# Splitting a layer's weights directly at the layer's end, in place of in its middle with a way over DRAM

## The diff under test

The cuts in steps 4 to 9, `w_cut`, `w_parts` and the transfers to and from them go. At the end of a layer ScalarE rounds each piece of `w_raw` straight into `w_hi` once the last projection with the old piece is done, and GpSimd subtracts into `w_lo`: pieces 0 and 1 at the end of the engines' first step with the new layer's number, pieces 2 to 5 inside the next one. The next layer's raw weights are loaded when the split is through. TensorE waits for the split piece in place of the transfer. The scale tables are loaded doubled, so that VectorE's table product has no broadcast dimension.

```diff
@@ sync
-                sp.dma_start(scales[:, :, k, :], rep).then_inc(ld_tab, 16)
+                sp.dma_start(scales[:, :, 2 * k, :], rep).then_inc(ld_tab, 16)
+                sp.dma_start(scales[:, :, 2 * k + 1, :], rep).then_inc(ld_tab, 16)
...
-            def put_parts(L):
-                for i in range(6):
-                    sl = slice(WCOL[i], WCOL[i] + 512)
-                    sp.wait_ge(hi_cut, 6 * L + i + 1)
-                    if L > 0:
-                        sp.wait_ge(w_in[i], 32 * L)
-                    sp.dma_start(w_parts[0, i], w_cut[:].bitcast(F32)).then_inc(hi_put, 16)
-                    sp.wait_ge(lo_cut, 6 * L + i + 1)
-                    sp.dma_start(w_parts[1, i], w_raw[:, sl]).then_inc(lo_put, 16)
...
-            def get_parts(L):
-                for u in range(6):
-                    sl = slice(WCOL[u], WCOL[u] + 512)
-                    sp.wait_ge(qkv_mm, 6 * NTILE * L + 6 * NTILE - 5 + u)
-                    sp.dma_start(w_hi[:, sl].bitcast(F32), w_parts[0, u]).then_inc(w_in[u], 16)
-                    sp.dma_start(w_lo[:, sl].bitcast(F32), w_parts[1, u]).then_inc(w_in[u], 16)
+            for L in range(DEPTH - 1):
+                sp.wait_ge(whi_done, 6 * L + 6)
+                sp.wait_ge(wlo_done, 6 * L + 6)
+                sp.dma_start(w_raw[:], wqkv[L + 1]).then_inc(ld_wqkv, 16)
@@ gpsimd
-            def cut_lo_at(q, L, cut):
-                if cut and FIRST_CUT <= q < FIRST_CUT + 6:
-                    i = q - FIRST_CUT
-                    sl = slice(WCOL[i], WCOL[i] + 512)
-                    pool.wait_ge(hi_cut, 6 * L + i + 1)
-                    gps.tensor_tensor(w_raw[:, sl], w_raw[:, sl], w_cut[:].bitcast(F32), ALU.subtract).then_inc(lo_cut, 1)
+            def split_lo_at(q, d, L, i):
+                if opening(q, d - 1) and later(L):
+                    split_lo(L, i)
...
                 stationary_lo(k - 1, 0, local(q, 1))
+                split_lo_at(q, 2, L, 3)
                 rotary_sum(k - 2, 1, 2)
+                split_lo_at(q, 2, L, 2)
                 scale_qk(k - 2, 0, 0)
                 scale_qk(k - 2, 0, 1)
+                split_lo_at(q, 2, L, 4)
                 scale_qk(k - 2, 0, 2)
                 scale_qk(k - 2, 0, 3)
                 scale_qk(k - 2, 1, 0)
                 scale_qk(k - 2, 1, 1)
+                split_lo_at(q, 2, L, 5)
                 rotary_sum(k - 2, 1, 3)
...
                 rotary_sum(k - 1, 1, 0)
-                cut_lo_at(q, L, cut)
+                split_lo_at(q, 1, L, 0)
                 normalise(k - 2, 1)
                 rotary_sum(k - 1, 1, 1)
+                split_lo_at(q, 1, L, 1)
@@ tensor
-                    if L == 0:
-                        pe.wait_ge(whi_done, u + 1)
-                        pe.wait_ge(wlo_done, u + 1)
-                    else:
-                        pe.wait_ge(w_in[u], 32 * L)
+                    pe.wait_ge(whi_done, 6 * L + u + 1)
+                    pe.wait_ge(wlo_done, 6 * L + u + 1)
@@ scalar
-            def split_hi(i):
+            def split_hi(L, i, first=False):
                 if i == 0:
-                    act.wait_ge(ld_wqkv, 16)
+                    act.wait_ge(ld_wqkv, 16 * L + 16)
+                if not first:
+                    act.wait_ge(qkv_mm, 6 * NTILE * L - 5 + i)
                 sl = slice(WCOL[i], WCOL[i] + 512)
                 nc.scalar.copy(w_hi[:, sl], w_raw[:, sl]).then_inc(whi_done, 1)
-            def cut_hi_at(q, L, cut):
-                if cut and FIRST_CUT <= q < FIRST_CUT + 6:
-                    i = q - FIRST_CUT
-                    sl = slice(WCOL[i], WCOL[i] + 512)
-                    if i == 0:
-                        act.wait_ge(ld_wqkv, 16 * L + 32)
-                    if i > 0 or later(L):
-                        act.wait_ge(hi_put, 96 * L + 16 * i)
-                        act.wait_ge(lo_cut, 6 * L + i)
-                    nc.scalar.copy(w_cut[:], w_raw[:, sl]).then_inc(hi_cut, 1)
...
                 ffn_rstd(k - 5)
-                cut_hi_at(q, L, cut)
                 exponent(k - 3, 1)
...
                 square_qk(k - 2, 1, 2)
+                split_hi_at(q, 2, L, 2)
                 evacuate_v(k - 2, 0, 0)
                 evacuate_v(k - 2, 0, 1)
                 square_qk(k - 2, 1, 3)
+                split_hi_at(q, 2, L, 3)
...
                 evacuate_v(k - 2, 1, 0)
+                split_hi_at(q, 2, L, 4)
                 ffn_gelu(k - 5, 1, opening(q, 5), L)
                 evacuate_v(k - 2, 1, 1)
+                split_hi_at(q, 2, L, 5)
...
                 square_qk(k - 1, 1, 0)
+                split_hi_at(q, 1, L, 0)
                 square_qk(k - 1, 1, 1)
+                split_hi_at(q, 1, L, 1)
@@ vector
-                tt(four(tabs), four(rot_base),
-                   scales[:, L, :, :].unsqueeze(2).broadcast_to([128, 2, 2, DH]), ALU.mult).then_inc(tabs_ready, 1)
+                tt(tabs[:], rot_base[:], scales[:, L, :, :].rearrange("p a b -> p (a b)"),
+                   ALU.mult).then_inc(tabs_ready, 1)
```

More of the change, by code:

```diff
@@ L35 @@
 NEWTON = 9
-FIRST_CUT = 4
 PAIRS = DEPTH * NQUAD
@@ L111, in transformer_program @@
         rot_base = sb("rot_base", [128, 4 * DH])
-        scales = sb("scales", [128, DEPTH, 2, DH])
+        scales = sb("scales", [128, DEPTH, 4, DH])
         tabs = sb("tabs", [128, 4 * DH])
@@ L123, in transformer_program @@
         w_lo = sb("w_lo", [128, 3 * INNER], F32R)
-        w_cut = sb("w_cut", [128, 512], F32R)
-        w_parts = nc.dram_tensor("w_parts", (2, 6, 128, 512), F32, kind="Internal").ap()
         wo_s = sb("wo_s", [128, 8, 128])
@@ L234, in transformer_program @@
         wlo_done, tabs_ready, vec_ready = sem("wlo_done"), sem("tabs_ready"), sem("vec_ready")
-        hi_cut, lo_cut, hi_put, lo_put = sem("hi_cut"), sem("lo_cut"), sem("hi_put"), sem("lo_put")
-        w_in = [sem(f"w_in{u}") for u in range(6)]
         ld_bias, bias_mm, gain_ready, w1_ready = sem("ld_bias"), sem("bias_mm"), sem("gain_ready"), sem("w1_ready")
@@ L249, in mid @@
             return ap.unsqueeze(1).broadcast_to([ap.shape[0], n, ap.shape[1]])
-        def four(t):
-            return t[:].rearrange("p (k v n) -> p k v n", k=2, v=2)
         def g3(ap, n):
@@ L345, in _ @@
             sp.dma_start(w2_s[:], w2[0]).then_inc(ld_w2, 16)
-            def put_parts(L):
-                for i in range(6):
-                    sl = slice(WCOL[i], WCOL[i] + 512)
-                    sp.wait_ge(hi_cut, 6 * L + i + 1)
-                    if L > 0:
-                        sp.wait_ge(w_in[i], 32 * L)
-                    sp.dma_start(w_parts[0, i], w_cut[:].bitcast(F32)).then_inc(hi_put, 16)
-                    sp.wait_ge(lo_cut, 6 * L + i + 1)
-                    sp.dma_start(w_parts[1, i], w_raw[:, sl]).then_inc(lo_put, 16)
-                sp.wait_ge(hi_put, 96 * L + 96)
-                sp.wait_ge(lo_put, 96 * L + 96)
-            def get_parts(L):
-                for u in range(6):
-                    sl = slice(WCOL[u], WCOL[u] + 512)
-                    sp.wait_ge(qkv_mm, 6 * NTILE * L + 6 * NTILE - 5 + u)
-                    sp.dma_start(w_hi[:, sl].bitcast(F32), w_parts[0, u]).then_inc(w_in[u], 16)
-                    sp.dma_start(w_lo[:, sl].bitcast(F32), w_parts[1, u]).then_inc(w_in[u], 16)
-            def next_layer(L):
+            for L in range(DEPTH - 1):
+                sp.wait_ge(whi_done, 6 * L + 6)
+                sp.wait_ge(wlo_done, 6 * L + 6)
+                sp.dma_start(w_raw[:], wqkv[L + 1]).then_inc(ld_wqkv, 16)
                 sp.wait_ge(wo_mm, NQUAD * L + NQUAD)
@@ L376, in next_layer @@
                 sp.dma_start(w2_s[:], w2[L + 1]).then_inc(ld_w2, 16)
[L378 to L386, removed]
             ov = out.rearrange("(p t) d -> t p d", t=TOK)
@@ L458, in normalise_x1, with split_lo @@
                                   ALU.mult).then_inc(y_normed, 1)
-            def split_lo(i):
-                pool.wait_ge(whi_done, i + 1)
+            def split_lo(L, i):
+                pool.wait_ge(whi_done, 6 * L + i + 1)
                 sl = slice(WCOL[i], WCOL[i] + 512)
@@ L508, in normalise, with step @@
                                   ALU.mult).then_inc(pn_ready, 1)
-            def cut_lo_at(q, L, cut):
-                if cut and FIRST_CUT <= q < FIRST_CUT + 6:
-                    i = q - FIRST_CUT
-                    sl = slice(WCOL[i], WCOL[i] + 512)
-                    pool.wait_ge(hi_cut, 6 * L + i + 1)
-                    gps.tensor_tensor(w_raw[:, sl], w_raw[:, sl], w_cut[:].bitcast(F32), ALU.subtract).then_inc(lo_cut, 1)
-            def step(k, q, L, cut=False):
+            def split_lo_at(q, d, L, i):
+                if opening(q, d - 1) and later(L):
+                    split_lo(L, i)
+            def step(k, q, L):
                 stationary_lo(k - 1, 0, local(q, 1))
+                split_lo_at(q, 2, L, 3)
                 rotary_sum(k - 2, 1, 2)
+                split_lo_at(q, 2, L, 2)
                 scale_qk(k - 2, 0, 0)
```

(26 more changed lines are left out.)

## What the kernel has to compute

```python
def attn_layer(x, Wqkv, qs, ksc, Wo):              # 16 heads of 64, INNER = 1024
    qkv = x @ Wqkv                                 # Wqkv: 128 x 3072, one per layer
    q, k, v = jnp.split(qkv, 3, -1)
    q = l2norm(q) * qs
    k = l2norm(k) * ksc
    q = q * cos * scale + rotate_half(q) * sin * scale
    k = k * cos * inv + rotate_half(k) * sin * inv
    out = local_attention(q, k, v)
    return out @ Wo

for i in range(DEPTH):                             # DEPTH = 6
    x = attn_layer(shift_tokens(x), Wqkv[i], q_scale[i], k_scale[i], Wo[i]) + x
    x = ffn_layer(shift_tokens(x), ln_g[i], ln_b[i], W1[i], b1[i], W2[i], b2[i]) + x
```

## Where the time went without the edit

| quantity | value |
|---|---|
| time, median of 3 runs | 2939.37 us (2938.77 to 2940.89) |
| profiled execution's own time, its span | 2940.01 us, 2938.2 us |
| busy: TensorE, VectorE, GpSimd, ScalarE | 95%, 89%, 81%, 78% |
| rounding of a piece into w_cut (ScalarE, x30), median | 617 ns, first at 194.4 us, last at 2208.5 us |
| subtraction of a piece (GpSimd, x30), median | 1272 ns |
| first output product (L854) | at 194.5 us |
| TensorE busy, 716 to 772 us (steps that cut) | 51.19 of 56 us, granted clock 0.97 |
| TensorE busy, 884 to 940 us (steps that do not) | 56.00 of 56 us, granted clock 1.00 |
| store of a piece, load of a w_hi piece, issue to landing | 2.0 us, 3.0 us |
| HBM traffic | 38.23 MB read, 17.83 MB written, 19 GB/s |
| last transposes of the step at the first layer change | TensorE at 594.46 us |

### Profiler output for the unedited kernel

One profiled execution on the slowest core, in us unless ns is written; L12 is line 12 of the kernel. 1 busy time (PEld: TensorE's weight loads), 2 busy tenths in 40 slices (PEclk: granted clock), 3 DMA queues, 4 the chain that ended last, 5 costly groups with the idle time before them and its releaser, 6 DMA issues.

```text
span 2938.2 us, 98320 instructions
## 1 busy us (share of the span) xinstructions
PE 2803.2 (95%) x39235; PEld 2290.8 (78%) x39235; DVE 2619.1 (89%) x3947; ACT 2281.2 (78%) x4224; POOL 2366.9 (81%) x2215
## 2 busy tenths in 40 slices
PE   7788999998999999999999899999899999999997
PEld 4667788887778887778888778888777888888886
DVE  4688899998899998889999789999889999999995
ACT  3566788887878887788887788888777888888885
POOL 3787888887888887888888788888788888888883
PEclk9899999999999999999999999999999999999999
DMA  4000000100000010010010000010000001000001
GB/s 128 25 5 23 17 27 2 45 14 23 16 34 2 2 57 16 16 41 2 2 45 14 30 16 27 2 45 14 22 16 13 2 2 57 5 2 2 2 2 30
DMA packets 37318, 62.36 MB, mean 21 GB/s; under 512 B 5248, under 2 KB 18560, under 8 KB 36096
## 3 DMA queue, kind: packets, MB, share of 16 engines
q1 hardware_dynamic: 36864, 56.06, 5.7%
HBM read 38.23 MB, written 17.83 MB: 19 GB/s over the span
## 4 chain that ended last, share of the span: by engine, by line
PE 72%; POOL 11%; issue 10%; ACT 4%; DVE 3%; DMA 1%; POOLq 0%; SPq 0%; ACTq 0%; DVEq 0%
PE o L854 9%; POOL arena L489 6%; PE o L841 6%; PE s L810 5%; PE o L793 5%; PE s L823 5%; PE p L883 4%; PE p L793 4%; PE p L714 4%; PE p L715 4%; PE p L716 4%; PE p L896 3%; POOL arena L498 2%; PE s L883 2%; PE o L716 2%
## 5 line engine op out<-in xcount | busy, mean ns | idle before, releaser
L489 POOL TENSOR_TENSOR arena<-arena 128x512 f32<-128x512 f32 x768 | 974.9, 1286 | 18.4 <-DVE arena L1515 2.2
L498 POOL TENSOR_TENSOR arena<-arena,rinv 128x512 f32<-128x512 f32 x768 | 778.6, 1046 | 204.2 <-DVE rinv L1566 204.2
L507 POOL TENSOR_TENSOR es<-es,sinv 128x1024 f32<-128x1024 f32 x192 | 365.4, 1903 | 219.6 <-DVE sinv L1607 219.6
L1502 DVE TENSOR_REDUCE ss<-sq 128x8 f32<-128x512 f32 x768 | 498.9, 670 | 4.9 <-ACT sq L1147 4.7
L1175 ACT ACTIVATE es<-es 128x1024 f32<-128x1024 f32 x192 | 203.3, 1059 | 199.7 <-DVE es L1590 194.7
L854 PE MATMUL o<-oT,wo_s 128*128 128x256 f32 x1536 | 357.1, 385 | 0.0
L1515 DVE TENSOR_TENSOR arena<-p,tabs 128x1024 f32<-128x1024 f32 x288 | 350.1, 1216 | 3.5 <-ACT sq L1147 3.5
L1515 DVE TENSOR_TENSOR arena<-o,tabs 128x1024 f32<-128x1024 f32 x288 | 350.4, 1217 | 0.1
L1598 DVE TENSOR_REDUCE ssum<-es 128x16 f32<-128x1024 f32 x192 | 233.4, 1216 | 101.6 <-ACT es L1175 101.5
L854 PEld LDWEIGHTS o<-oT,wo_s 128*128 128x128 f32 x1536 | 284.0, 190 | 41.2
L714 PE MATMUL p<-w_hi,xs_hi 128*128 128x512 f32 x576 | 292.2, 507 | 4.5 <-DVE xT L1646 3.4
(11 more groups left out here) (239 smaller groups left out, 6905.4 us busy)
## 6 DMA issues: line engine op xcount, KB each, us to landing
w_raw<-in_wqkv SPq DMA_DIRECT2D x6, 1536.0 KB, 6.7
w_parts<-w_cut SPq DMA_DIRECT2D x30, 256.0 KB, 2.0
w_parts<-w_raw SPq DMA_DIRECT2D x30, 256.0 KB, 2.1
w_hi<-w_parts SPq DMA_DIRECT2D x30, 256.0 KB, 3.0
w_lo<-w_parts SPq DMA_DIRECT2D x30, 256.0 KB, 3.9
wo_s<-in_wo SPq DMA_DIRECT2D x6, 512.0 KB, 3.7
out_x<-xtok SPq DMA_DIRECT2D x8, 256.0 KB, 2.8
w_raw<-in_w SPq DMA_DIRECT2D x6, 341.0 KB, 4.1
```

Of the source, the lines that this page charges most:

```text
L489: gps.tensor_tensor(total, cosine, sine[:, :, ::-1, :], ALU.add).then_inc(add_done, 1)
L498: gps.tensor_tensor(g3(ad[:, c, :], DH), g3(ad[:, c, :], DH), bc(rinv[:, 8 * c:8 * c + 8], DH), ALU.mult).then_inc(rv_done, 1)
L507: gps.tensor_tensor(g3(es[:, a, :], S), g3(es[:, a, :], S), bc(sinv[:, a, :], S), ALU.mult).then_inc(pn_ready, 1)
L1502: v.tensor_reduce(ss[:, 8 * c:8 * c + 8], g3(sq[:, u, :], DH), AX_X, ALU.add).then_inc(ss_red, 1)
```

## Timing with the edit

Change in run time: -2.9%.

| kernel | median us | runs | ratio to before, 95% interval |
|---|---|---|---|
| before | 2939.07 | 2937.51 to 2940.89 | |
| changed | 2853.6 | 2851.24 to 2854.47 | 0.9708 [0.9691, 0.9725] |

The change takes 85 us away, 2.9%. The profiled execution took 2853.59 us, its span is 2850.5 us against 2938.2.

A forecast was written before the change was run, and what follows sets the result against it. TensorE was taken to bound steady steps at 27.62 us, and ScalarE's copy waiting on GpSimd's subtraction to lengthen cutting steps. 2939 - 102 for that loop + 15 for five layer changes = 2852 us, 8 in 10 between 2839 and 2875.

The forecast's parts named there:

- a steady step is TensorE's: From one output product to the next, 27.62 us pass with TensorE always on the chain; ScalarE and GpSimd keep some idle time.
- the steps that cut weights are longer: Six steps in each of the first five layers: ScalarE's copy into w_cut waits for GpSimd's subtraction, 124.9 us over 21 waits.
- The way over DRAM: The change also removes the DRAM traffic of the cut weights, which was said to bound nothing.
- 21.6 us of excess in each of four layers: Layer of sixteen steps: 464.22 us against 442.6 for steady ones with 0.71 more at its start, so 21.6 excess.
- 16.0 in the first: First layer, thirteen steps from 194.5 to 569.54: 16.0 us over thirteen steady ones.
- 3 us per layer change: Twelve operations packed into each layer's end lose 3 us per layer change, 15 us for five.
- a last scaling 4.3 us later: GpSimd at the layer change: the last scaling comes about 4.3 us later, of which 2 are slack before its transposes.
- ScalarE's up to 2: ScalarE at the layer change, busy without a gap there, adds up to 2 us.
- idle times of 1.03 and 2.18 us on GpSimd: Layer's end: three of GpSimd's six subtractions of 1.27 us go where these idle times stand.
- some of the loss was to lie in the granted clock: Part of the 3 us lost per layer change was put down to the granted clock; no separate size given.
- 87 forecast: Whole kernel: from 2939 us, 102 us gained less 15 us lost, giving 2852 us; faster by over 0.2% at 0.96.
- The strongest way to a slower kernel: TensorE waits for six copies and subtractions, 11.3 us, plus 14 to refill, every change: 2962 us; slower by over 0.2% 0.02.

## Afterwards

### Why the prediction came out right, and which of its terms missed

**What bounds.** The prediction said that a steady step is TensorE's, 27.62 us, and that the steps that cut weights are longer because ScalarE's copy waits for GpSimd's subtraction of the step before. The removal of that wait is the main cause of the gain, and it is shown: with nothing but that copy moved to the end of ScalarE's step the old kernel took 2841.0 us in place of 2939, with every transfer over DRAM and every copy and subtraction kept. ScalarE works through its instructions in order, so a copy that waits 5.9 us also holds up the softmax exponential behind it; GpSimd's normalisation and next subtraction depend on that exponential, and the circle closes at 30.7 us a step (copies at 754.56 and 785.22). TensorE's waits for what stands behind the exponential fell from 71.6 to 1.0 us. The way over DRAM, at 19 GB/s, cost little by itself: with it kept and the copy late a layer took 443.8 us, 0.9 more than without any split. In the old order one late store in each of four layers also made the copy wait 9.5 us in place of 5.9.

**The size of the gain.** The prediction read 21.6 us of excess in each of four layers and 16.0 in the first, 102 in all. Measured against the changed kernel, with its own loss of 3.72 us per change added back: a layer went from 464.24 to 446.58 us, so 17.66 + 3.72 = 21.4; the first one, counted from its first output product, from 403.4 to 389.4, so 14.0 + 3.72 = 17.7. Sum 103 us. The first layer was read 1.7 us too small because its first steps are shorter than a steady one: without splits after layer 0 the first two took 26.5 and 27.1 us, not 27.62. The method, one layer's length less sixteen steady steps, needs no model of the loop.

**The size of the loss.** The prediction put 3 us per layer change, 15 in all; measured were 3.7 and 19. Without any split after layer 0 the changed kernel took 2837.4 us, 16 less, and a layer 442.9 us in place of 446.6. This is the term that was a little small, and that it came so near is in part luck, since its parts were less good than its sum: GpSimd's was 2.3 us (a last scaling 4.3 us later, less 2 of slack) and ScalarE's up to 2. Three steps in it missed. First, idle times of 1.03 and 2.18 us on GpSimd were to take three subtractions; the second kept 0.94 us of idling, since the short VectorE operations that GpSimd's scalings wait for (the Newton operations) took 1.2 to 1.3 us beside the subtractions, in place of 0.22. The last scaling came 5.1 us later, not 4.3. Secondly, ScalarE's copies were to add up to 2 us; with the copies alone a layer was 0.4 us longer than without splits, with the subtractions alone 3.7, the full loss. Thirdly, some of the loss was to lie in the granted clock; it stayed at 1.00 through the layer change.

**The sum.** 103 - 19 = 84 us against 85.5 measured and 87 forecast; in the profiled executions 3.9 us more came from an earlier first output product (190.6 against 194.5 us). That time also differs between kernels with the same start (187.9 to 195.0), so no effect of the change is shown in it. The strongest way to a slower kernel, TensorE waiting for all six pieces in line at 25 us a change, did not come: TensorE never waited for a piece of the weights after layer 0, only at the transposes, 1.71, 0.97 and 0.41 us at the first change.

### What to carry to other kernels

In a software pipeline on in-order queues, ask of every wait what stands behind it. A small helper operation with one shared buffer, put at the head of a step, can tie two engines into a loop that is longer than either one's work; moving it about 25 us down its own queue gave 98 us here, more than the 85 of the redesign, and should be tried first. The length of one period less the steady steps in it gives the size of such a loss in one subtraction, before any mechanism is understood; it holds where the steps without the loss are known, and was 1.7 us off in the first layer, where they were not all steady.

### What the runs showed of the hardware

VectorE operations of 128x64 elements with two operands in SBUF took 0.22 us while GpSimd stood idle and 1.20 to 1.32 us beside a GpSimd instruction of 1.28 us, ending within 0.1 us of it. In the changed kernel this met three of the seven such operations in the chain at each layer change, and a fourth took 0.48 us; in the old one at the same place it met none. The chain has an operation with one operand in SBUF at its head that was also seen at 1.20 us beside a GpSimd sum (in the old kernel at 579.61 us, where the next such operation took 0.20). The Trainium skill, in "SBUF — State Buffer", section "Who interferes with whom", says that a VectorE instruction with two SBUF inputs contends with a GpSimd instruction that reads SBUF, and calls the ports that the two share an exclusive lock. The trace agrees with that, by 1.21 against 0.22 us. That a collision is visible does not make it the price: with two of the three stretched operations back at 0.22 us, by moving two subtractions behind the first scalings, the kernel was no faster (2856.7 against 2853.6 us), and the last scaling on GpSimd came no earlier.
